# Self attention on one Trainium2 core: the mixing matmuls of two head groups in a row, at every second group

## The chip, the core and the metric

The kernel runs on one core of a Trainium2 chip. The core has TensorE (matrix products, its results go to PSUM, eight banks here), VectorE, ScalarE and GpSimd for elementwise work, and SyncE (SP), which starts DMA transfers. Each engine works through its own list of instructions in order and waits on semaphores that others raise. The metric is the device time of one execution in microseconds (us), the median of several runs.

## The reference

Three layers with a residual each, on x of 4 x 256 tokens x 256 features: a cross attention to a context of 4 x 4096 tokens, a causal self attention with 16 heads of 16 features, and a soft mixture of experts. The change is in the self attention:

```python
qkv = hidden_states @ c_attn_w + c_attn_b
q, k, v = jnp.split(qkv, 3, axis=-1)                 # 16 heads of 16
scores = jnp.einsum('bhqd,bhkd->bhqk', q, k) / jnp.sqrt(jnp.float32(hd))
scores = jnp.where(causal[None, None], scores, mask_value)
attn = jax.nn.softmax(scores, axis=-1)               # three heads also weighted by token region
...
out = jnp.einsum('bhqk,bhkd->bhqd', attn, v)
out = out.transpose(0, 2, 1, 3).reshape(B, S, D)
out = out @ c_proj_w + c_proj_b
```

## The kernel before

The function `self_attention` runs over 16 groups: 4 batch entries (b) times 4 groups (g) of 4 heads. Group G is 4 b + g. The order on each engine is written out by hand; there is no scheduler. What each engine does for a group:

- TensorE, `score(G, part)`: three banks of scores. Part 0 holds the first 128 queries of the four heads, parts 1 and 2 the second 128 queries of two heads each, with a product of the identity and the causal mask added (L1231 and L1235 for part 0, L1239 and L1241 for the others). Each bank is used again for the next group, so `score` waits until ScalarE has read it.
- VectorE, `maxima` (L1450): the negated row maxima of a part. `invert_sums` (L1458): the reciprocals of the row sums.
- ScalarE, `exps`: the exponentials with their sums, part 0 in L1378, parts 1 and 2 in L1384.
- GpSimd, `normalise` (L1128, L1131): the exponentials times the reciprocals. It also copies the values into a padded layout, `pad_values` (L1122).
- TensorE, `transpose(G)`: twelve transpositions of the attention weights into three banks (L1252, L1253, L1257).
- ScalarE, `transposed` (L1391), and VectorE, `transposed` (L1463): the copies of these banks into the buffer `pT`, one by ScalarE and two by VectorE. `pT` has two halves, used by turns.
- TensorE, `mix(G)`: the weights times the values, eight matmuls of 32 columns (the profile counts sixteen), L1269 and L1272, into the bank `psO`; two groups share one half of it.
- ScalarE, `output` (L1395): after each second group the copy of a half of `psO`. TensorE, `project_out(b)` (L1281): after each fourth group the output projection of a batch entry. VectorE, `add_output` (L1560 to L1573) and `normed` (L1507): its sum, the statistics and the norm for the next layer.

On TensorE the loop runs over the groups with the scores ahead: turn i has parts 1 and 2 of group i + 2, `transpose(i)`, part 0 of group i + 3, and `mix(i - 1)`. In the first turns stand the late query, key and value projections too (`project_qk`, L1184, and `project_v`, L1191), in turns 5, 9 and 13 `project_out`, in the last two the transpositions for the next layer (`transpose_normed`, L1289). VectorE and ScalarE have loops of the same shape: parts 1 and 2 of group i + 2, the copies of the transpositions of group i, part 0 of group i + 3. `transpose(i)` waits for `normalise` of its group and for the copies of group i - 1; `mix(i)` waits for the copies of group i.

Of the kernel before, what the change touches and what calls it, by code (L numbers as in the profile page):

```python
# [45 lines left out]
def at_least(eng, sem, value):  # L46

    if not isinstance(value, int) or value > 0:
        eng.wait_ge(sem, value)
# [980 lines left out]
def self_attention(nc, x_sb, x_stats, x_mv, x_ve, x_rstd, ident, kept, more, qk_dram, phi_dram):  # L1030
    MASKED = -3.0e38
    GROUPS = B * NG
    LAST = B - 1
    AHEAD = 4
    with ExitStack() as st:  # L1035
# [3 lines left out]
        def sem(name):  # L1039
            return st.enter_context(nc.semaphore(name))  # L1040
# [45 lines left out]
        v_mm, values_v, vpad_g = sem("v2_mm"), sem("values_v"), sem("vpad_g")  # L1086
# [93 lines left out]
        def _(pe):  # L1180
            def project_qk(s):
                rows, tokens = qk_stage(s)
                for c in range(DH):
                    last = nc.tensor.matmul(psX[:], w_qkv[:, c, rows * P:(rows + 1) * P], hT[:, c, tokens],  # L1184
                                            start=c == 0, stop=c == 1)
                last.then_inc(qk_mm, 1)

            def project_v(s):
                for t in range(2):
                    for c in range(DH):  # L1190
                        last = nc.tensor.matmul(bank[V_BANK[s]][:, t * D:(t + 1) * D],  # L1191
                                                hT[:, c, (2 * s + t) * P:(2 * s + t + 1) * P], w_qkv[:, c, 2 * D:3 * D],
                                                start=c == 0, stop=c == 1)
                last.then_inc(v_mm, 1)
# [22 lines left out]
            def transpose_second():  # L1217
                pe.wait_ge(h_v, TT + QT * B)
                for c in range(DH):
                    for q in range(QT):  # L1220
                        last = nc.tensor.transpose(psX[:, c * S + q * P:c * S + (q + 1) * P],
                                                   kept.h2[:, QT * (LAST % 2) + q, c * P:(c + 1) * P], ident[:])
                last.then_inc(h2T_mm, 1)

            def score(G, part):
                g = G % NG
                to = psS[part]
                at_least(pe, exp_a, 2 * GH * (G - 1) + HEADS_DONE[part] if G else 0)
                if part == 0:
                    for h in range(GH):  # L1230
                        nc.tensor.matmul(to[:, h * P:(h + 1) * P], queries_at(G, g * GH + h, 0, P), keys_at(G, g * GH + h, P),  # L1231
                                         start=h == 0, stop=False)
                    if G == 0:
                        pe.wait_ge(consts_g, 2)
                    last = nc.tensor.matmul(to[:], ident_bf[:], causal[:].unsqueeze(1).broadcast_to([P, GH, P]), start=False, stop=True)  # L1235
                else:
                    for i in range(2):
                        head = g * GH + 2 * (part - 1) + i
                        nc.tensor.matmul(to[:, i * S:(i + 1) * S], queries_at(G, head, P, P), keys_at(G, head, S),  # L1239
                                         start=i == 0, stop=False)  # L1240
                    last = nc.tensor.matmul(to[:].rearrange("p (h k) -> p h k", h=2)[:, :, P:S], ident_bf[:],  # L1241
                                            causal[:].unsqueeze(1).broadcast_to([P, 2, P]), start=False, stop=True)
                last.then_inc(s_mm, 1)

            def transpose(G):
                g = G % NG
                pe.wait_ge(norm_g, 2 * G + 2)
                at_least(pe, pT_a, G)
                at_least(pe, pT_v, 2 * G)
                for h in range(GH):  # L1250
                    to = psT[h // 2][:, (h % 2) * S:(h % 2 + 1) * S]
                    nc.tensor.transpose(to[:, 0:P], eA[:, g, h, :], ident[:])  # L1252
                    last = nc.tensor.transpose(to[:, P:S], eB[:, g, h, 0:P], ident[:])  # L1253
                    if h % 2:
                        last.then_inc(t_mm, 1)
                for h in range(GH):
                    last = nc.tensor.transpose(psT[2][:, h * P:(h + 1) * P], eB[:, g, h, P:S], ident[:])  # L1257
                last.then_inc(t_mm, 1)

            def mix(G):  # L1260
                b, g = G // NG, G % NG
                half = g // 2
                if g % 2 == 0:
                    pe.wait_ge(vpad_g, 8 * b + 4 * half + 4)
                    at_least(pe, o_a, DH * b + half)
                pe.wait_ge(pT_a, G + 1)
                pe.wait_ge(pT_v, 2 * G + 2)
                for h in range(GH):
                    nc.tensor.matmul(psO[h * CG:(h + 1) * CG, half * S:(half + 1) * S], v_pad[:, 0, g * GH + h, :],  # L1269
                                     pT[:, g % 2, h // 2, (h % 2) * S:(h % 2 + 1) * S], start=g % 2 == 0, stop=False)  # L1270
                for h in range(GH):
                    last = nc.tensor.matmul(psO[h * CG:(h + 1) * CG, half * S + P:(half + 1) * S], v_pad[:, 1, g * GH + h, :],  # L1272
                                            pT[:, g % 2, 2, h * P:(h + 1) * P], start=False, stop=g % 2 == 1)
                last.then_inc(av_mm, 1)

            def project_out(b):
                pe.wait_ge(o_a, DH * (b + 1))
                for q in range(QT):
                    t = QT * b + q
                    for c in range(DH):  # L1280
                        last = nc.tensor.matmul(psX[:, q * D:(q + 1) * D], oT[:, c, t * P:(t + 1) * P], w_proj[:, c, :],  # L1281
                                                start=c == 0, stop=c == 1)
                last.then_inc(out_mm, 1)

            def transpose_normed(b):
                pe.wait_ge(xh_v, QT * (b + 1))
                for c in range(DH):
                    for q in range(QT):
                        last = nc.tensor.transpose(psS[b][:, c * S + q * P:c * S + (q + 1) * P],  # L1289
                                                   h_nat[:, QT * b + q, c * P:(c + 1) * P], ident[:])  # L1290
                last.then_inc(xhT_mm, 1)
# [15 lines left out]
            for i in range(GROUPS):  # L1307
                if i + 2 < GROUPS:
                    score(i + 2, 1)
                    score(i + 2, 2)  # L1310
                if i == 0:
                    pe.wait_ge(attT_a, B)
                    pe.wait_ge(values_v, 2)
                    pe.wait_ge(xadd_v, QT * B)
                transpose(i)
                if i == 0:
                    transpose_second()
                if i + 3 < GROUPS:
                    if i == 5:
                        for s in (4, 5):  # L1320
                            pe.wait_ge(rows_in[s], 16 * NPART)
                        pe.wait_ge(frows_v, 10)
                    if i == 7:
                        for s in (6, 7):
                            pe.wait_ge(rows_in[s], 16 * NPART)
                    score(i + 3, 0)
                if i == 1:
                    pe.wait_ge(rest_v, 5)
                    project_qk(5)
                    pe.wait_ge(values_v, 3)  # L1330
                if i:
                    mix(i - 1)
                if i == 0:
                    pe.wait_ge(h2T_a, B)
                    project_qk(4)
                if i in (1, 2):
                    pe.wait_ge(rest_v, i + 5)
                    project_qk(i + 5)
                if i == 3:
                    pe.wait_ge(rest_v, 8)  # L1340
                    project_v(3)
                if i == 5:
                    pe.wait_ge(values_v, 4)
                    project_out(0)
                if i == 9:
                    pe.wait_ge(out_v, 1)
                    project_out(1)
                if i == 13:
                    pe.wait_ge(out_v, 2)
                    project_out(2)  # L1350
                if i >= GROUPS - 2:
                    pe.wait_ge(exp_a, 2 * GH * GROUPS)
                    transpose_normed(i - GROUPS + 2)
            mix(GROUPS - 1)
            pe.wait_ge(out_v, 3)
            project_out(LAST)
# [868 lines left out]
```

## Time and profile before

| | us |
|---|---|
| median of 3 runs (551.38 to 552.09) | 551.5 |
| span of the profiled execution | 551.2 |
| TensorE matmuls busy | 531.2 (96%) |
| VectorE busy | 361.7 (66%) |
| ScalarE busy | 363.7 (66%) |
| GpSimd busy | 361.6 (66%) |

The span is the time from the first to the last instruction of one execution. The self attention lies between about 257 and 351 us of it. The busy shares are means over the whole program, whose stages differ. A matmul's end is modelled, so that successive matmuls overlap in the rows: what one costs is read from the start of the next.

### The profile page before, as it was taken

Reading aid. Unit: us, or ns where it says so; the run is one execution under the profiler, and the core shown is the slowest. Engines: PE = TensorE matmul, PEld = TensorE weight load, DVE = VectorE, ACT = ScalarE, POOL = GpSimd, SP = SyncE. Lnnn points to the kernel's source line nnn. Section 1 sums busy time; section 2 is a strip of 40 time slices with the busy share of each in tenths; the row PEclk is TensorE's granted clock in tenths of the full one; section 3 lists DMA queues with packets and bytes.
Section 4 is the critical chain, followed back from the end, with each engine's and each line's share of the span. In section 5 each row is a group of like instructions: output and inputs, shape, how many; then the busy total and the mean of one; then the engine's idle time right before and its main releaser. Section 6 shows DMA issues by size and latency. Waiting matters only on the chain. (4 is left out here: it accounts for less than half of the span.)

```text
span 551.2 us, 9406 instructions
## 1 busy us (share of the span) xinstructions
PE 531.2 (96%) x3280; PEld 414.9 (75%) x3280; DVE 361.7 (66%) x736; ACT 363.7 (66%) x1016; POOL 361.6 (66%) x282
## 2 busy tenths in 40 slices
PE   8989899999999999999989898999999999899998
PEld 8767788888888888877756665555655887688897
DVE  2795344556454445454778898698999998698330
ACT  3435856746665775883688887359999895766320
POOL 2765989568685794863758876146465899788500
DMA  8563373774744634247329800400000733978110
GB/s 294 173 229 125 119 278 110 225 274 169 268 159 168 230 116 153 77 114 171 60 86 190 222 1 1 140 15 1 1 1 1 134 96 106 346 238 262 45 49 29
DMA packets 38669, 75.45 MB, mean 137 GB/s; under 512 B 3408, under 2 KB 27360, under 8 KB 37728
## 3 DMA queue, kind: packets, MB, share of 16 engines
q1 hardware_dynamic: 36864, 68.57, 40.6%
q10 hardware_dynamic: 1760, 6.30, 3.2%
q8 instruction: 26, 0.43, 0.3%
q14 instruction: 19, 0.16, 0.1%
HBM read 68.56 MB, written 6.30 MB: 136 GB/s over the span
## 5 line engine op out<-in xcount | busy, mean ns | idle before, releaser
L392 POOL TENSOR_TENSOR ctxT_lo<-front,ctxT_hi 128x1024 fp32r<-128x1024 f32 x32 | 76.7, 2405 | 46.1 <-ACT ctxT_hi L705 46.0
L505 PE MATMUL ps<-ctx_both,pT_hi 128*128 128x512 f32 x256 | 94.0, 408 | 0.0
L397 POOL TENSOR_TENSOR ctx_both<-ctx_in,ctx_both 128x1024 fp32r<-128x1024 f32 x32 | 76.5, 2395 | 14.6 <-ACT ctx_both L710 14.6
L509 PE MATMUL ps<-ctx_both,pT_lo 128*128 128x256 f32 x256 | 71.2, 280 | 0.0
L1823 PE MATMUL ps<-front,turned 128*128 128x512 f32 x128 | 59.7, 593 | 0.3 <-PEq L1035 0.3
L877 DVE TENSOR_SCALAR_CACHE_REDUCE first<-ps,qbk 128x512 f32<-128x512 f32 x32 | 24.0, 750 | 54.2 <-PE ps L487 54.1
L729 ACT CAST pT_hi<-ps 128x512 fp32r<-128x512 f32 x64 | 34.2, 590 | 35.9 <-PE ps L498 35.8
L505 PEld LDWEIGHTS ps<-ctx_both,pT_hi 128*128 128x128 f32 x256 | 48.1, 188 | 10.3
L885 DVE TENSOR_TENSOR pT_lo<-ps,pT_hi 128x512 fp32r<-128x512 f32 x64 | 41.2, 685 | 20.9 <-ACT pT_hi L729 20.8
L482 PE MATMUL ps<-ctxT_hi,qk_hi 128*128 128x512 f32 x128 | 51.6, 403 | 0.6 <-POOL ctxT_lo L392 0.5
L1968 ACT ACTIVATE comb<-comb,cneg 128x64 f32<-128x64 f32 x128 | 51.0, 420 | 0.0
L482 PE MATMUL ps<-ctxT_lo,qk_hi 128*128 128x512 f32 x128 | 50.3, 393 | 0.0
L509 PEld LDWEIGHTS ps<-ctx_both,pT_lo 128*128 128x128 f32 x256 | 48.3, 189 | 0.2
L705 ACT CAST ctxT_hi<-front 128x1024 fp32r<-128x1024 f32 x32 | 33.7, 1057 | 12.4 <-DMA front<-in_ctx_turned_dram 7.7
L1759 POOL TENSOR_TENSOR comb<-comb,cinv 128x512 f32<-128x512 f32 x32 | 40.6, 1285 | 0.8 <-DVE cinv L2086 0.8
L487 PE MATMUL ps<-ctxT_hi,qk_lo 128*128 128x512 f32 x128 | 39.7, 391 | 0.0
L1823 PEld LDWEIGHTS ps<-front,turned 128*128 128x128 f32 x128 | 24.1, 190 | 19.4 <-issue 17.9
L1746 POOL TENSOR_TENSOR more<-more,dinv 128x512 f32<-128x512 f32 x24 | 25.1, 1052 | 19.5 <-DVE dinv L2073 19.5
L1875 PE MATMUL ps<-y_hi,comb_lo 128*128 128x256 f32 x128 | 36.1, 282 | 0.0
L1131 POOL TENSOR_TENSOR eB<-eB,rinv 128x1024 f32<-128x1024 f32 x16 | 30.3, 1896 | 8.4 <-DVE rinv L1458 8.4
L498 PEld LDWEIGHTS ps<-ident,wide 128*128 128x128 f32 x256 | 29.3, 141 | 8.4 <-ACT wide L720 3.8
L498 PE MATMUL ps<-ident,wide 128*128 128x128 f32 x256 | 33.6, 274 | 2.0 <-ACT wide L720 1.8
(263 smaller groups left out, 1438.0 us busy)
## 6 DMA issues: line engine op xcount, KB each, us to landing
front<-in_ctx_turned_dram SPq DMA_DIRECT2D x32, 512.0 KB, 4.6
ctx_in<-in_ctx_dram SPq DMA_DIRECT2D x32, 512.0 KB, 3.5
back<-in_L_ffn_expert_w_dram SPq DMA_DIRECT2D x11, 1024.0 KB, 5.5
turned<-in_L_ffn_expert_w_dram SPq DMA_DIRECT2D x5, 1024.0 KB, 7.0
phi_piece<-in_phi_turned_dram ACTq DMA_DIRECT2D x8, 512.0 KB, 7.2
phi_less_dram<-phi_piece ACTq DMA_DIRECT2D x4, 512.0 KB, 3.5
front<-phi_less_dram SPq DMA_DIRECT2D x1, 2048.0 KB, 14.5
front<-in_L_ffn_expert_b_dram SPq DMA_DIRECT2D x4, 512.0 KB, 9.5
```

The lines of the kernel that those rows point to most:

```text
L392: nc.gpsimd.tensor_tensor(ctxT_lo[:, n % RING, :, :], turned_in[:, n % SLOTS, :, :], ctxT_hi[:, n % RING, :, :].bitcast(F32), ALU.subtract ...
L397: nc.gpsimd.tensor_tensor(ctx_both[:, m % RING, :, 1, :], by_tile(m), ctx_both[:, m % RING, :, 0, :].bitcast(F32), ALU.subtract).then_inc( ...
L482: nc.tensor.matmul(pS[q][:], qk_hi[:, dh, q * P:(q + 1) * P], k[:, n % RING, dh, :], start=dh == 0 and k is ctxT_hi, stop=False)
L487: last = nc.tensor.matmul(pS[q][:], qk_lo[:, dh, q * P:(q + 1) * P], ctxT_hi[:, n % RING, dh, :], start=False, stop=dh == DH - 1)
L498: last = nc.tensor.transpose(to[q][:, j * P:(j + 1) * P], probs[:, c % 2, q, j * P:(j + 1) * P], ident[:])
L505: nc.tensor.matmul(pO[q][:], pT_hi[:, c % 2, q, j * P:(j + 1) * P], ctx_both[:, m % RING, j, :, :].rearrange("p k d -> p (k d)"), start=c ...
L509: return nc.tensor.matmul(pO[q][:, 0:D], pT_lo[:, c % 2, q, j * P:(j + 1) * P], ctx_both[:, m % RING, j, 0, :], start=False, stop=c == NCH ...
L885: nc.vector.tensor_tensor(pT_lo[:, c % 2, q, :], probs_banks(c)[q][:], pT_hi[:, c % 2, q, :].bitcast(F32), ALU.subtract).then_inc(probsTlo ...
L1759: nc.gpsimd.tensor_tensor(part, part, cinv[:, c, :].unsqueeze(1).broadcast_to([P, EB, NS]), ALU.mult).then_inc(cmul_g, 1)
L1823: last = nc.tensor.matmul(psL[u % 4][:], hT[:, c, t * P:(t + 1) * P], phiT[:, c, cols], start=c == 0, stop=c == DH - 1)
L1875: last = nc.tensor.matmul(psY[t], comb_lo[:, t, cols], y_hi[:, s, :], start=False, stop=s == ST - 1, skip_group_check=True)
L1968: nc.scalar.activation(column, column, ACT.Exp, bias=cneg[:, c, p:p + 1], accum_out=csum[:, c, p:p + 1]).then_inc(cslot_a, 1)
```

## The change

In an odd turn no mixing matmul is left. In an even turn from 2 on, `mix(i - 2)` and `mix(i - 1)` stand one behind the other between part 2 of the scores and `transpose(i)`; the last two groups' stand behind the loop. The wait for the third values goes to turn 2, ahead of the first mixing. No other engine's list changes.

```diff
+                if i == 2:
+                    pe.wait_ge(values_v, 3)
+                if i and i % 2 == 0:
+                    mix(i - 2)
+                    mix(i - 1)
                 transpose(i)
...
                     project_qk(5)
-                    pe.wait_ge(values_v, 3)
-                if i:
-                    mix(i - 1)
...
+            mix(GROUPS - 2)
             mix(GROUPS - 1)
```

TensorE at the end of turn 1 and in turn 2, before. L1184 is a query or key projection, L1239 and L1241 are the score parts 1 and 2, L1252 and what follows the transpositions, L1231 and L1235 the next group's part 0:

```order
L1235 MATMUL ps<-causal,ident_bf 128x512
L1184 MATMUL ps<-turned,w_qkv 128x512 x2
L1269 MATMUL ps<-pT,v_pad 32x256 x4
L1272 MATMUL ps<-pT,v_pad 32x128 x4
L1184 MATMUL ps<-turned,w_qkv 128x512 x2
L1239 MATMUL ps<-back,front 128x256 x2
L1241 MATMUL ps<-causal,ident_bf 128x2x128
L1239 MATMUL ps<-back,front 128x256 x2
L1241 MATMUL ps<-causal,ident_bf 128x2x128
L1252 MATMUL ps<-ident,eA 128x128
```

The same place now:

```order
L1235 MATMUL ps<-causal,ident_bf 128x512
L1184 MATMUL ps<-turned,w_qkv 128x512 x4
L1239 MATMUL ps<-back,front 128x256 x2
L1241 MATMUL ps<-causal,ident_bf 128x2x128
L1239 MATMUL ps<-back,front 128x256 x2
L1241 MATMUL ps<-causal,ident_bf 128x2x128
L1269 MATMUL ps<-pT,v_pad 32x256 x4
L1272 MATMUL ps<-pT,v_pad 32x128 x4
L1269 MATMUL ps<-pT,v_pad 32x256 x4
L1272 MATMUL ps<-pT,v_pad 32x128 x4
L1252 MATMUL ps<-ident,eA 128x128
```

The block of group 0 went from between the two projections of turn 1 to behind the scores of turn 2, with the block of group 1 behind it.

TensorE from the end of turn 5 to the transpositions of turn 6, before, with the first output projection (L1281):

```order
L1235 MATMUL ps<-causal,ident_bf 128x512
L1269 MATMUL ps<-pT,v_pad 32x256 x4
L1272 MATMUL ps<-pT,v_pad 32x128 x4
L1281 MATMUL ps<-w_proj,h1T 128x256 x4
L1239 MATMUL ps<-more 128x256 x2
L1241 MATMUL ps<-causal,ident_bf 128x2x128
L1239 MATMUL ps<-more 128x256 x2
L1241 MATMUL ps<-causal,ident_bf 128x2x128
L1252 MATMUL ps<-ident,eA 128x128
```

The same place now:

```order
L1235 MATMUL ps<-causal,ident_bf 128x512
L1281 MATMUL ps<-w_proj,h1T 128x256 x4
L1239 MATMUL ps<-more 128x256 x2
L1241 MATMUL ps<-causal,ident_bf 128x2x128
L1239 MATMUL ps<-more 128x256 x2
L1241 MATMUL ps<-causal,ident_bf 128x2x128
L1269 MATMUL ps<-pT,v_pad 32x256 x4
L1272 MATMUL ps<-pT,v_pad 32x128 x4
L1269 MATMUL ps<-pT,v_pad 32x256 x4
L1272 MATMUL ps<-pT,v_pad 32x128 x4
L1252 MATMUL ps<-ident,eA 128x128
```

The block ahead of the projection is gone, and two stand ahead of the transpositions of turn 6.

TensorE at turn 14, with the last output projection of the loop ahead, now (before, L1281 had one block ahead of it, and the transpositions followed it directly):

```order
L1281 MATMUL ps<-w_proj,h1T 128x256 x4
L1269 MATMUL ps<-pT,v_pad 32x256 x4
L1272 MATMUL ps<-pT,v_pad 32x128 x4
L1269 MATMUL ps<-pT,v_pad 32x256 x4
L1272 MATMUL ps<-pT,v_pad 32x128 x4
L1252 MATMUL ps<-ident,eA 128x128
```

The blocks of groups 12 and 13 stand ahead of the transpositions of group 14; group 13's stood behind them.

## Rows read from the trace of the kernel before

**Rows 1.** Waits, 257 to 352 us: who waited for whom, total us, times, longest.

```profile
ACT eA L1378 <- DVE nmax L1450: 7.5, 12, 2.8
ACT eB L1384 <- DVE nmax L1450: 5.6, 10, 1.1
DVE nmax L1450 <- PE ps L1241: 4.6, 3, 2.4
```

**Rows 2.** Order of time, TensorE, turns 2 and 3: start us, us, engine, line, operation, shapes.

```profile
285.08 0.27 PE L1252 MATMUL ps<-ident,eA 128*128 128x128 f32 x1
...
286.62 0.38 PE L1235 MATMUL ps<-causal,ident_bf 128*128 128x512 bf16 x1
286.93 0.64 PE L1269 MATMUL ps<-pT,v_pad 128*32 128x256 f32 x8
...
287.71 1.99 PE L1184 MATMUL ps<-turned,w_qkv 128*128 128x512 f32 x4
289.54 0.38 PE L1239 MATMUL ps<-back,front 96*128 96x256 bf16 x2
```

**Rows 3.** Order of time, VectorE, turns 2 and 3; in brackets idle time before it.

```profile
286.87 1.27 DVE L1463 COPY pT<-ps 128x512 f32<-128x512 f32 x2
...
288.15 0.66 DVE L1450 TENSOR_REDUCE nmax<-ps 128x4 f32<-128x512 f32 x1
290.07 0.69 DVE L1450 TENSOR_REDUCE nmax<-ps 128x2 f32<-128x512 f32 x1 [1.26 <-PE ps L1241]
```

**Rows 4.** Order of time, ScalarE, the first exponential of group 5's part 0.

```profile
288.89 0.39 ACT L1378 ACTIVATE eA<-ps,nmax 128x128 f32<-128x128 f32 x1
```

**Rows 5.** Order of time, TensorE, turns 5 and 6.

```profile
301.70 0.39 PE L1231 MATMUL ps<-more 99*128 99x128 bf16 x4 [0.40 <-ACT eA L1378]
...
303.02 1.99 PE L1281 MATMUL ps<-w_proj,h1T 128*128 128x256 f32 x8
304.85 0.38 PE L1239 MATMUL ps<-more 99*128 99x256 bf16 x2
...
305.52 0.27 PE L1252 MATMUL ps<-ident,eA 128*128 128x128 f32 x1
```

**Rows 6.** Order of time, VectorE, turn 6.

```profile
305.38 0.69 DVE L1450 TENSOR_REDUCE nmax<-ps 128x2 f32<-128x512 f32 x1 [0.94 <-PE ps L1241]
...
306.69 1.28 DVE L1463 COPY pT<-ps 128x512 f32<-128x512 f32 x2
308.08 0.18 DVE L1458 RECIPROCAL rinv<-esum 128x4 f32<-128x4 f32 x1
308.17 0.66 DVE L1450 TENSOR_REDUCE nmax<-ps 128x4 f32<-128x512 f32 x1
```

**Rows 7.** Order of time, TensorE: part 2 of turn 8, transpositions of turn 10.

```profile
313.25 0.39 PE L1239 MATMUL ps<-more 96*128 96x256 bf16 x2 [0.41 <-ACT eB L1384]
...
323.59 0.27 PE L1252 MATMUL ps<-ident,eA 128*128 128x128 f32 x1
```

**Rows 8.** Order of time, VectorE: the copies of turns 8 and 10.

```profile
316.23 1.28 DVE L1463 COPY pT<-ps 128x512 f32<-128x512 f32 x2
...
325.64 1.28 DVE L1463 COPY pT<-ps 128x512 f32<-128x512 f32 x2
```

**Rows 9.** Order of time, TensorE, turn 14: the first transposition, then the block behind.

```profile
341.92 0.30 PE L1252 MATMUL ps<-ident,eA 128*128 128x128 f32 x1 [0.32 <-ACT pT L1391]
...
343.36 0.64 PE L1269 MATMUL ps<-pT,v_pad 128*32 128x256 f32 x8
```

**Rows 10.** Order of time, VectorE, turns 14 and 15.

```profile
343.03 1.29 DVE L1463 COPY pT<-ps 128x512 f32<-128x512 f32 x2 [1.47 <-PE ps L1253]
344.23 0.68 DVE L1560 TENSOR_TENSOR x_sb<-ps,x_sb 128x512 f32<-128x512 f32 x1
...
346.03 1.28 DVE L1463 COPY pT<-ps 128x512 f32<-128x512 f32 x2
```

**Rows 11.** Windows: busy us (and count) by engine, granted clock, DMA share, GB/s.

```profile
280.00:290.00 10.00, 8.68 (x70) 4.96 (x69) 5.58 (x12) 8.38 (x32) 6.53 (x6) 1.00 0.47 128
```

## The prediction

> **What bounds the kernel now.** I read the waits of the self attention first, then the order of time of each engine there, turn by turn. "Turn i" is one pass of the loop over the 16 head groups, T(i) its twelve transpositions, S0, S1 and S2 the three score parts, M(i) the mixing matmuls of group i. In the waits the large entries are not those of TensorE: ScalarE's exponentials wait for VectorE's row maxima 7.5 and 5.6 us, and VectorE's maxima wait for TensorE only 4.6 us, in three pieces [rows 1]. So the stage runs mostly on a loop of ScalarE and VectorE: exponentials, reciprocal, maximum, exponentials. TensorE is busy, but in an ordinary turn it waits for that loop: S2 at 313.25 came 0.41 us after TensorE was free, when ScalarE had emptied the bank [rows 7]. Only in a few turns is TensorE late for the loop: turns 2 and 3 (the maximum at 290.07 had waited 1.26 us for S1) [rows 3], turn 6 behind the first output projection (0.94 us at 305.38) [rows 6], and the end, where no new scores come and VectorE waited 1.47 us for T(14) [rows 10]. A change of TensorE's order is worth what it does there, and what it uses up of the slack elsewhere.
>
> **What the change does.** No matmul is added or taken away. One block M(i) costs 0.78 us (286.93 to 287.71) [rows 2]. In odd turns the block that stood behind S0 goes; in even turns two blocks stand between S2 and T(i), 1.56 us, and the block behind S0 goes. Seen from S1 of an even turn on: its scores come 0.78 us sooner in TensorE's order, its T(i) and the S0 behind it 0.78 us later, and from the next odd turn's S1 on nothing has moved. T(i) in an even turn moves by the whole 1.56 us where TensorE had been waiting ahead of S1 or S2 anyway, since then the block taken from there only lengthens a wait.
>
> Who needs what moved: the mixing results are read by ScalarE's copies of psO after blocks 1, 3, 5 and so on. These blocks now stand ahead of the transpositions of the same turn, so those copies, and GpSimd's filling of v_pad that waits for the same counts, get their release sooner, not later. The buffer pT has two halves; M(i-2) still stands ahead of T(i), so ScalarE and VectorE need no new wait to overwrite it. SP waits for scores alone and is not passed by anything. The wait for values 3 moves one turn later and had long been met. What is left is T(i): behind it stand on VectorE two copies, 1.28 us together [rows 6], and behind these the maximum of S0, which releases ScalarE.
>
> How late may T(i) be? Where VectorE waits for T (turn 14), its copies start 1.11 us after the first transposition (341.92, 343.03) [rows 9, 10]. So the slack of a turn is the start of its copies, less the start of T, less 1.11 us.
>
> Turn 2: 286.87 - 285.08 - 1.11 = 0.68 us [rows 2, 3]. S1 and S2 stood there unhindered behind a projection that waits for VectorE, so T(2) moves by the full 1.56 us, and the copies by 0.88 us. The maximum of group 5 (288.15) follows the copies directly, and ScalarE's exponentials of that group began 0.74 us after its start (288.89), without a wait between [rows 3, 4]. On TensorE the projection at 287.71 loses M(1) behind S0 and gains two blocks: 0.78 us later, and with it S1 at 289.54, for which the maximum at 290.07 had waited [rows 2, 3]. Both routes say the same: the loop is **0.87 us** late from here, and at VectorE and ScalarE I see no idle time up to turn 5 that this could use up.
>
> Turns 5 and 6: S0 of group 8 waits for ScalarE (301.70, idle 0.40) [rows 5], so it is 0.87 us late, at 302.57. Then M(4) is gone, so the output projection starts at 303.02 + 0.87 - 0.78 = 303.11, takes 1.83 us to S1 (304.85 before) and 0.67 us more to the end of S2 (305.52): 305.61. Here the delay is paid back. But now two blocks follow: T(6) at 307.17 instead of 305.52, 1.65 us later, and the slack is 306.69 - 305.52 - 1.11 = 0.06 us. The copies come 1.59 us later, the maximum behind them a little less (it followed 1.48 us after the start of copies that take 1.28 us, the rest was waiting for a reciprocal): at 308.28 + 1.28 + 0.09 = 309.65 instead of 308.17 [rows 5, 6]. The loop is **1.45 us** late from here; this takes the place of the 0.87 us and is not added to them.
>
> Turns 8 and 12: TensorE waits for ScalarE ahead of S2, so the scores stay and T moves. S2 at 313.25, 0.33 us for it (half of the 0.67 us above), 1.56 us of mixing, 1.11 us to the copies: 316.25, and the copies started at 316.23 [rows 7, 8]. Slack and displacement just cancel: **0**, and if I am off by a tenth of a microsecond a turn it shows. I take turns 4 and 12 as turn 8. Turn 10 stands behind an output projection like turn 6 (T moves by 1.56 - 0.78 = 0.78 us), but its slack is 325.64 - 323.59 - 1.11 = 0.94 us [rows 7, 8]: 0.
>
> Turn 14: T(14) waited for pT of group 13 (idle 0.32, ScalarE's copy) [rows 9]. M(13) needs the same copy and now stands ahead of T(14): 0.78 us that nothing covers. VectorE waits for T(14), then adds the third output and takes its statistics (344.23), then copies T(15) (346.03), and the last mixing and the last projection wait for that [rows 10]. M(14), now behind T(15), lies in the time of those copies. So **0.78 us**.
>
> Sum: 1.45 + 0 + 0.78 = 2.2 us. The profiled execution is 551.2 us of span, so 553.4; the median of the runs shown is 551.5, 0.3 more, which I add: **553.7 us**. What follows the stage starts when its last projection is out and moves as a whole.
>
> Bounds of the price of a pair: the trace shows no two blocks in a row. At most it is two of the single ones, 1.56 us. At least one entry is saved: the last score matmul started 0.31 us ahead of the block (286.62, 286.93) [rows 2]; even if all of this went, 1.25 us are left. I take 1.56, the nearest row; with 1.25 turn 6 costs 1.14 and the sum is 1.9. The trace has TensorE change from whole-array scores to 32-column mixing at each of these entries, and no row prices the change apart from the matmul in it. The Trainium skill, TensorEngine Tiling (Array Packing), section Tiling Modes (Key Properties), says that a change of tiling mode drains TensorE; by that rule the pair saves one such change, and the sum would lie nearer to the 1.9 us than to the 2.2.
>
> **The rivals.**
> Faster: the grouping saves eight changes between whole-array and 32-column matmuls, each at most the 0.31 us above, 2.5 us in all, and if TensorE's own work set the end of every turn, the time would be 549.0 us. This is what the Trainium skill's rule on draining (the page named above) would be worth at best. Against it: TensorE waits for ScalarE ahead of S2 in the ordinary turn [rows 7], and what it saves there lengthens a wait.
> Absorbed: the 0.87 and 1.45 us are used up later by waits that I take for part of the loop, and only turn 14 is left, 0.8 us: 552.3 us. For it: turns lengthened by VectorE's output statistics or by pads have idle time on ScalarE. Against it: that idle time waits for VectorE, which is itself late.
> Much slower: the slack of turns 4, 8, 10 and 12 doesn't hold, since it cancels by hundredths only, and each loses up to one whole block, 0.78 us: 2.2 + 3.1 = 5.3 us, 556.8 us. It decides once the copies of VectorE in turn 8 wait for T(8). Half of it is more likely than all.
> That the change doesn't do what it says is left out: the listing shows the new order on TensorE.
>
> **How the numbers follow.** The forecast, between 1.3 and 3.0 us slower, 0.55; more than that, 0.20; absorbed (0 to 1.1 us), 0.18; faster, 0.07. About 0.2% (1.1 us) is what a measurement here can tell from no change. Slower by more 0.77, within it 0.16, faster by more 0.07. For 8 in 10 I leave out the faster end and the upper half of the slow rival: 552.2 to 555.3 us.
>
> **What would show it.** In the profile after: VectorE's copies of pT in turn 6 wait for TensorE by over 1 us, and the maximum behind them comes about 1.4 us later than before; the same copies in turn 8 start with at most 0.1 us of waiting; TensorE's idle ahead of S1 and S2 in even turns grows by about 0.8 us; T(14) starts about 2.2 us later than before, with M(13) directly ahead; the self attention's last projection too, and after that both traces run at one distance. The forecast is wrong if a pair takes clearly less than 1.25 us, if TensorE's granted clock, 1.00 around turn 1 before [rows 11], falls in the gap of turn 1 that M(0) leaves, or if ScalarE and VectorE make up the 0.87 or 1.45 us within a turn or two.

## The result and the profile after

| | before | changed |
|---|---|---|
| median, us | 551.44 | 557.29 |
| lowest to highest, us | 551.38 to 552.09 | 556.93 to 558.28 |
| ratio, 95% interval | | 1.0100 (1.0085 to 1.0115) |
| mean granted TensorE clock of the profiled execution | 1.000 | 0.994 |
| first transposition of T(0) to the next layer's first matmul, us | 80.91 | 86.17 |

The changed kernel is 5.85 us slower; 2.2 were forecast. The reported times hold 1.8 us more than the span of the same execution (556.93 and 555.1), and the cross attention ahead came to its end 1.30 us sooner in this execution than in the profile of before, so spans of different executions don't compare to a microsecond. The last line of the table does: between T(0), ahead of the first moved block, and the end of the stage, the changed kernel needs 5.26 us more. Two rows of each kernel give it, by the order of time of TensorE. Before:

```profile
270.27 0.27 PE L1252 MATMUL ps<-ident,eA 128*128 128x128 f32 x1
...
351.18 2.38 PE L1823 MATMUL ps<-front,turned 128*128 128x512 f32 x5 [0.32 <-PEq L1035]
```

After:

```profile
268.97 0.27 PE L1252 MATMUL ps<-ident,eA 128*128 128x128 f32 x1
...
355.14 1.10 PE L1826 MATMUL ps<-front,turned 128*128 128x512 f32 x2 [0.32 <-PEq L1035]
```

In what follows "later" is counted from T(0), that is, the row after, less the row before, plus 1.30 us. VectorE's copies of pT after, in order of time (to be held against [rows 3, 6, 8, 10]), with the maximum behind those of turn 6:

```profile
286.45 1.29 DVE L1466 COPY pT<-ps 128x512 f32<-128x512 f32 x2 [0.78 <-PE ps L1253]
...
306.72 1.29 DVE L1466 COPY pT<-ps 128x512 f32<-128x512 f32 x2 [0.42 <-PE ps L1253]
...
308.01 0.66 DVE L1453 TENSOR_REDUCE nmax<-ps 128x4 f32<-128x512 f32 x1
...
317.72 1.29 DVE L1466 COPY pT<-ps 128x512 f32<-128x512 f32 x2 [1.56 <-PE ps L1253]
...
338.16 1.29 DVE L1466 COPY pT<-ps 128x512 f32<-128x512 f32 x2 [1.56 <-PE ps L1253]
...
346.99 1.29 DVE L1466 COPY pT<-ps 128x512 f32<-128x512 f32 x2 [2.23 <-PE ps L1253]
```

These are turns 2, 6, 8, 12 and 14. They come 0.88, 1.33, 2.79, 4.49 and 5.26 us later (turn 12 stood at 334.97 before). The maximum of turn 6 comes 1.14 us later, and from there to the copies of turn 8 there are 1.65 us more, to those of turn 12 another 1.70, to those of turn 14 another 0.77. Turns 8 and 12 were forecast at nothing. What happened there stands in the windows of the changed kernel: busy us and count by engine, then the granted clock, the DMA share, GB/s.

```profile
280.00:290.00 10.00, 8.70 (x74) 5.68 (x75) 5.34 (x10) 7.66 (x30) 7.28 (x7) 1.00 0.59 148
...
310.00:320.00 10.00, 8.01 (x74) 5.75 (x75) 7.28 (x19) 7.03 (x31) 6.22 (x10) 0.83 0.34 140
...
330.00:340.00 10.00, 7.94 (x74) 5.46 (x73) 7.28 (x19) 7.16 (x31) 6.21 (x10) 0.83 0.01 2
```

The granted clock is under 1.00 in the last two of these stretches. TensorE's order of time shows it in the length of single matmuls. The rows are the pair and the first transposition of turn 2, at full clock; the first output projection, in turn 5; then the end of turn 7 and turn 8, where the rows from 313.53 on are longer:

```profile
283.88 0.64 PE L1269 MATMUL ps<-pT,v_pad 128*32 128x256 f32 x8
284.34 0.40 PE L1272 MATMUL ps<-pT,v_pad 128*32 128x128 f32 x8
284.56 0.61 PE L1269 MATMUL ps<-pT,v_pad 128*32 128x256 f32 x8
284.99 0.40 PE L1272 MATMUL ps<-pT,v_pad 128*32 128x128 f32 x8
285.32 0.33 PE L1252 MATMUL ps<-ident,eA 128*128 128x128 f32 x1
...
301.67 1.89 PE L1281 MATMUL ps<-w_proj,h1T 128*128 128x256 f32 x8
...
310.36 0.38 PE L1231 MATMUL ps<-more 96*128 96x128 bf16 x4 [0.70 <-ACT eA L1381]
310.58 0.38 PE L1235 MATMUL ps<-causal,ident_bf 128*128 128x512 bf16 x1
312.18 0.39 PE L1239 MATMUL ps<-more 96*128 96x256 bf16 x2 [1.22 <-ACT eB L1387]
...
313.09 0.39 PE L1239 MATMUL ps<-more 96*128 96x256 bf16 x2 [0.41 <-ACT eB L1387]
313.32 0.28 PE L1241 MATMUL ps<-causal,ident_bf 128*128 128x256 bf16 x1
313.53 0.80 PE L1269 MATMUL ps<-pT,v_pad 128*32 128x256 f32 x8
...
314.50 1.10 PE L1269 MATMUL ps<-pT,v_pad 128*32 128x256 f32 x8
315.36 0.68 PE L1272 MATMUL ps<-pT,v_pad 128*32 128x128 f32 x8
315.96 0.48 PE L1252 MATMUL ps<-ident,eA 128*128 128x128 f32 x1
316.23 0.42 PE L1253 MATMUL ps<-ident,eB 128*128 128x128 f32 x1
```

A pair takes 1.44 us in turn 2 (283.88 to 285.32) and 2.43 us in turn 8 (313.53 to 315.96), a transposition there 0.42 instead of 0.27 us, and from T(8) to VectorE's copies there pass 1.76 us in place of 1.11. That is 0.99 + 0.65 = 1.64 us, the whole loss of the turn. TensorE had waited 0.70, 1.22 and 0.41 us shortly before; in the kernel before, the waits there were 0.22, 0.43 and 0.41 us, and M(6) stood in the middle of them.

### The profile page after: what moved, and what is told of

Same layout as the page of the kernel before. It is cut to its first block and busy times, and to the rows that moved or that the text cites. A ratio compares the mean times of both kernels' runs of the same rounds, so it can differ in the third digit from the quotient of the medians.

```text
span 555.1 us, 9406 instructions
## 1 busy us (share of the span) xinstructions
PE 532.0 (96%) x3280; PEld 417.4 (75%) x3280; DVE 362.0 (65%) x736; ACT 363.7 (66%) x1016; POOL 361.6 (65%) x282
```

## Experiments

The lengths are from T(0) to the next layer's first matmul, in the profiled execution of each run, less the 80.91 us of before. The clock is the mean over that execution. Every execution without a profile carries such a mean too, and the last column counts those at 0.999 or more, out of all. One stretch at the lower level takes about 0.003 off the mean: not8 and skip have 0.997 with one such stretch in the trace, the changed kernel 0.994 with two.

| run | length less before, us | clock | median, us | before beside it, us | ratio (95%) | executions at full clock |
|---|---|---|---|---|---|---|
| changed kernel | +5.26 | 0.994 | 557.29 | 551.44 | 1.0100 (1.0085 to 1.0115) | 0 of 4 |
| fill | +2.00 | 1.000 | 554.43 | 551.69 | 1.0047 (1.0032 to 1.0061) | 6 of 9 |
| split | +0.10 | 1.000 | 553.32 | 551.69 | 1.0024 (1.0009 to 1.0038) | 1 of 12 |
| not8 | +3.59 | 0.997 | 554.79 | 551.69 | 1.0047 (1.0032 to 1.0063) | 2 of 8 |
| skip | -0.06 | 0.997 | 551.59 | 551.69 | 0.9993 (0.9980 to 1.0006) | 1 of 10 |
| fill1 | +1.98 | 1.000 | 553.87 | 551.53 | 1.0039 (1.0025 to 1.0053) | 5 of 5 |
| split_fill | +0.06 | 1.000 | 551.69 | 551.53 | 1.0004 (0.9995 to 1.0012) | 11 of 11 |
| tail | +0.74 | 1.000 | 552.45 | 551.53 | 1.0016 (1.0005 to 1.0027) | 9 of 10 |
| one | -0.25 | 1.000 | 551.50 | 551.53 | 0.9999 (0.9988 to 1.0010) | 10 of 11 |

The first four experiments ran on one chip, the last four on another. The kernel before, run beside them, was at 0.997 in 3 of 28 executions on the first (554.27 to 554.58 us, where the median of the other 25 is 551.65) and in none of 27 on the second. So a lower clock, 2.7 us longer, happens in the kernel before too, though seldom; no trace shows its place.

A "hole" is the wait that a moved block leaves on TensorE.

### fill: work in the holes of turns 7 and 11

```diff
                     score(i + 3, 0)
+                if i in (7, 11):
+                    pe.wait_ge(out_v, i // 4)
+                    for _ in range(4):
+                        nc.tensor.matmul(psX[:], ident_bf[:], causal[:].unsqueeze(1).broadcast_to([P, GH, P]), start=True, stop=True)
```

> The changed kernel with four matmuls of the identity and the causal mask into the idle bank 3, behind S0 in turns 7 and 11, where M(6) and M(10) stood before. They add 0.9 us of TensorE's work in a wait of 1.2 us; nothing reads them. Theory (TensorE's clock falls because those blocks left a hole, and turns 8 and 12 lose 1.65 us each by it): granted clock 1.00 in turns 8 and 12, the pair of blocks back from 2.4 to 1.5 us, and 3.3 us less than the changed kernel, 554.0. Rival (two 32-column blocks in a row are slow there for another reason, the clock goes along with it): no less than 556.8. Second rival (what is put in the wait delays S1): over 557.3.

The same turn in its order of time on TensorE:

```profile
311.09 1.02 PE L1335 MATMUL ps<-causal,ident_bf 128*128 128x512 bf16 x4
312.47 0.39 PE L1239 MATMUL ps<-more 96*128 96x256 bf16 x2 [0.35 <-ACT eB L1391]
...
313.82 0.64 PE L1269 MATMUL ps<-pT,v_pad 128*32 128x256 f32 x8
...
315.25 0.33 PE L1252 MATMUL ps<-ident,eA 128*128 128x128 f32 x1
```

The pair takes 1.43 us, the clock stays at 1.00, and VectorE's copies of turn 8 start without a wait, as they did before the change:

```profile
316.38 1.29 DVE L1470 COPY pT<-ps 128x512 f32<-128x512 f32 x2
```

The pairs and their places are those of the changed kernel; only the holes are filled. So the 3.3 us of turns 8 and 12 come from the clock, and the clock fell because of the holes. A reason for the slow pairs in the pairs themselves falls. The median, 554.43, came out near the expected 554.0, with a spread from 553.07 to 555.57: six executions at full clock have a median of 554.01, the three at 0.997 one of 555.46.

### split: one block ahead of the transpositions, one behind

```diff
                 if i and i % 2 == 0:
                     mix(i - 2)
-                    mix(i - 1)
                 transpose(i)
...
                     project_qk(5)
+                if i and i % 2 == 0:
+                    mix(i - 1)
```

> The changed kernel with only M(i-2) ahead of the transpositions of an even turn; M(i-1) stands behind S0 as before. The hole at turns 7 and 11 stays, T(i) moves by one block in place of two. Theory (the loss is what T(i)'s displacement and its lower clock exceed the slack by): the clock falls in turns 8 and 12, their copies come 0.3 us late each, turn 2 costs 0.1, turn 6 and turn 14 nothing: 551.4 + 0.7 = 552.1. Rival (each fall of the clock costs its 1.65 us whatever the slack): 554.7 or more.

In the profiled execution the clock did not fall, though waits of 1.22 and 0.41 us stand ahead of turn 8's block, as in the changed kernel (its 0.70 us ahead of S0 is missing). TensorE at turn 8:

```profile
311.25 0.39 PE L1239 MATMUL ps<-more 96*128 96x256 bf16 x2 [1.22 <-ACT eB L1388]
...
312.16 0.39 PE L1239 MATMUL ps<-more 96*128 96x256 bf16 x2 [0.41 <-ACT eB L1388]
...
312.59 0.64 PE L1269 MATMUL ps<-pT,v_pad 128*32 128x256 f32 x8
313.05 0.40 PE L1272 MATMUL ps<-pT,v_pad 128*32 128x128 f32 x8
313.38 0.33 PE L1252 MATMUL ps<-ident,eA 128*128 128x128 f32 x1
```

The profiled execution is the only one of twelve at full clock. Six have 0.997, that is one fall, and a median of 552.93; five have 0.994, two falls, and a median of 554.12, against 551.83 for the profiled one. So the clock fell as expected, but a fall costs some 1.1 us here: more than the 0.3 of the theory (552.1) and less than the 1.65 of the rival (554.7); the median of all, 553.32, meets neither. Which holes these falls belong to isn't recorded. The hole of turn 1, 2.10 us, is left in this kernel as well, so the price of a fall in turn 8 or 12 alone is not shown.

At full clock the stage is only 0.10 us longer, with one block in place of two. In turn 2 T moves by 0.89 us, more than its slack of 0.68, and the copies come 0.23 us later; most of that comes back behind turn 6, as in the run one below. The copies of turns 8 and 12 come 0.11 us later, as those of turn 7 do, so these two turns add nothing.

### not8: pairs in turns 2, 4, 6, 10 and 14 alone

```diff
-                if i and i % 2 == 0:
+                if i in (2, 4, 6, 10, 14):
                     mix(i - 2)
                     mix(i - 1)
...
                     project_qk(5)
+                if i in (7, 8, 11, 12):
+                    mix(i - 1)
```

> The changed kernel with the old places in turns 7, 8, 11 and 12 alone; pairs stand in turns 2, 4, 6, 10 and 14. Theory: no fall of the clock; turns 2 to 6 cost 1.1 us together and turn 14 0.75, as read in the changed kernel's trace: 551.4 + 1.9 = 553.3. Rival (each of the seven even turns costs alike, 5.85 / 7 = 0.84 us): 551.4 + 4.2 = 555.6.

Turns 7, 8, 11 and 12 kept their clock, as expected. But the expectation had no fall at all, and here it fell in turn 1, at the 2.10 us of waiting that M(0) leaves between two projections. Order of time on TensorE:

```profile
276.72 1.98 PE L1184 MATMUL ps<-turned,w_qkv 128*128 128x512 f32 x4 [0.41 <-DVE qk_rest L1447]
280.80 3.66 PE L1184 MATMUL ps<-turned,w_qkv 128*128 128x512 f32 x4 [2.10 <-DVE qk_rest L1447]
```

The projection took 3.66 instead of 1.98 us, 1.68 more, and it is on the path (the maximum of turn 2 waits for the scores behind it). The length is 3.59 us over before; less 1.68, that is 1.91, where 1.9 were expected from the pairs. The two of eight executions at full clock say the same without a subtraction: 553.38 and 553.79 us, 1.7 and 2.1 above the 551.69 of before; the six at 0.997 have a median of 554.91. The changed kernel's profiled execution has the same hole at the same place, 2.10 us, and its clock stayed at 1.00 there (window 280 to 290 above). A hole lets the clock fall in some executions and not in others.

### skip: a hole, and no displaced transpositions

```diff
-                if i:
+                if i and i not in (7, 11):
                     mix(i - 1)
...
-                                     pT[:, g % 2, h // 2, (h % 2) * S:(h % 2 + 1) * S], start=g % 2 == 0, stop=False)
+                                            pT[:, g % 2, h // 2, (h % 2) * S:(h % 2 + 1) * S], start=g % 2 == 0 or G in (7, 11), stop=False)
+                if G in (7, 11):
+                    last.then_inc(av_mm, 1)
```

> The kernel before without the mixing of groups 6 and 10, which is left out; nothing else is moved. Less work, and the same hole in turns 7 and 11 as in the changed kernel. Theory (the hole makes the clock fall, the slack of turn 8 hides what it costs when T stays in its place): granted clock under 1 in turns 8 and 12, T(8) to its copies up to 0.65 us slower, time within 0.4 us of before, 551.4. Rival (the clock falls because of the pairs, not the hole): clock 1.00, time the same or less. Second rival (a fall costs its 1.65 us in any case): 554.7.

In turn 8 the clock held, but the waits there (0.68, 0.76 and 0.41 us) were not those of the changed kernel. In turn 12 they were (0.32, 1.29 and 0.41, against 0.35, 1.29 and 0.41), and there the clock fell. TensorE's order of time in turn 12, and the window:

```profile
329.85 0.39 PE L1239 MATMUL ps<-more 96*128 96x256 bf16 x2 [1.29 <-ACT eB L1386]
...
330.76 0.39 PE L1239 MATMUL ps<-more 96*128 96x256 bf16 x2 [0.41 <-ACT eB L1386]
...
331.28 0.45 PE L1252 MATMUL ps<-ident,eA 128*128 128x128 f32 x1
331.52 0.42 PE L1253 MATMUL ps<-ident,eB 128*128 128x128 f32 x1
```

```profile
331.00:334.50 3.50, 3.48 (x20) 3.03 (x17) 2.53 (x6) 3.15 (x16) 2.93 (x2) 0.52 0.00 0
```

No pair stands there, so it is the hole that lets the clock fall. And the fall costs nothing: VectorE's copies of turn 12 start at 333.74, 64.66 us after T(0) at 269.08, against 64.70 before (334.97 and 270.27), and the median is that of before. It was so in more than the profiled execution: nine of the ten are under full clock, the seven of them at 0.997 with a median of 551.49 us, and the one at full clock took 551.47. T(12) ran for longer, but it stood in its old place and had turn 12's whole slack, 1.34 us (copies at 334.97, T(12) at 332.52, 1.11 us between them at least), ahead of it. The 1.65 to 1.70 us of a fall in the changed kernel are thus not the price of the clock but of both together: displacement took the slack, and then each slow matmul counted.

### fill1: the hole of turn 1 too

```diff
                     project_qk(5)
+                    pe.wait_ge(values_v, 3)
+                    for _ in range(8):
+                        nc.tensor.matmul(psO[:], ident_bf[:], causal[:].unsqueeze(1).broadcast_to([P, GH, P]), start=True, stop=True)
```

> The kernel of the run fill with eight such matmuls more, into the still unused bank 7, in the hole of turn 1 (2.10 us of waiting between the two projections, which M(0) had stood in). Theory (the clock falls at a hole in some executions and not in others; the run not8 fell in turn 1, the run fill did not in its profile but may in others): no execution falls any more, the stage takes 2.0 us more than before as in fill's trace, the runs lie within 0.8 us of each other, median 551.7 + 2.0 = 553.7. Rival (the spread of fill, 553.07 to 555.57, comes from elsewhere): median 554.4, spread as in fill.

Median 553.87, five executions within 0.6 us (553.52 to 554.11), all at full clock, as expected. With every hole filled the changed order costs about the 2.2 us that the prediction had summed for it at full clock: 2.0 us by the stage, 2.3 by the medians.

### split_fill: split with the holes filled

> The kernel of the run split with the holes of turns 1, 7 and 11 filled in the same way. Split's profile shows a stage only 0.1 us longer than before and a clock of 1.00, its runs a median 1.6 us above before. Theory (in the other executions the clock fell at a hole): median within 0.5 us of before, 551.8, runs close together. Rival (what split loses lies outside the clock): median 553.3 again.

Median 551.69, no measurable difference from before, runs from 551.43 to 552.55. All eleven executions are at full clock, where eleven of split's twelve were not. So the 1.6 us that split lost in the median went with the holes; which hole it was in which execution stays open. The two runs are of different chips, but the clock of the kernel before differs far less between these (3 of 28 and none of 27).

### tail: M(13) ahead of T(14), alone

```diff
+                if i == 14:
+                    mix(i - 1)
                 transpose(i)
...
-                if i:
+                if i and i != 14:
                     mix(i - 1)
```

> The kernel before with one move: M(13) ahead of T(14) instead of behind it. Theory: both wait for ScalarE's copy of group 13, so the whole block delays T(14), VectorE's copies, the sum of the third output, and all that follows by 0.75 us; clock 1.00; 551.7 + 0.75 = 552.4. Rival (the last mixing waits for something else): 551.7.

The stage is 0.74 us longer, the median 0.9 (552.45, where 552.4 was expected; one of ten executions, 554.87, is at 0.997). M(13) now waits for ScalarE's copy, and the whole block delays T(14) (341.92 in [rows 9], where T(14) itself had waited for it):

```profile
340.01 0.64 PE L1269 MATMUL ps<-pT,v_pad 128*32 128x256 f32 x8 [0.28 <-ACT pT L1393]
340.47 0.40 PE L1272 MATMUL ps<-pT,v_pad 128*32 128x128 f32 x8
340.80 0.33 PE L1252 MATMUL ps<-ident,eA 128*128 128x128 f32 x1
```

### one: M(4) alone, from behind S0 to ahead of T(6)

```diff
+                if i == 6:
+                    mix(i - 2)
                 transpose(i)
...
-                if i:
+                if i and i != 5:
                     mix(i - 1)
```

> The kernel before with one move: M(4) goes from behind S0 in turn 5 to ahead of T(6), so that the first output projection and S1 of turn 6 come 0.8 us sooner and T(6) as before. In split's trace the step from turn 5 to turn 7 gained 0.2 us. Theory: the stage is 0.2 us shorter, 551.5, less than the measurement tells, but to be read in the trace; clock 1.00. Rival: no gain, as T(6) and its copies stay where they are.

The stage is 0.25 us shorter in the trace: the scores of turn 6 come sooner and T(6) no later. The median, 551.50, is that of before; a gain of 0.05% can't be told by the times. Of the two moves tried alone it is the one that gained something, and it leaves a block ahead of an even turn's transpositions where TensorE was itself the late one.

## Why the prediction was wrong

- **What bounds the stage**: right. Where T(i) kept within its slack, nothing was lost: in split_fill T(8) comes 0.77 us later and its copies 0.07, as late as those of turn 7.
- **The price of a pair at full clock**, between 1.25 and 1.56 us: right, 1.44 (turn 2). T(2) moved by 1.54 us in all (285.32 after, 285.08 before), entry included. The Trainium skill, TensorEngine Tiling (Array Packing), section Tiling Modes (Key Properties), has a change of tiling mode drain TensorE; the trace agrees in so far as a pair took 0.12 us less than two single blocks of 0.78.
- **Turn 2**: forecast 0.87, came 0.88 us at the copies and 0.82 from turn 3 on. But the two routes did not "say the same": the second by its own figures gave 0.78, and the maximum of turn 3 that waits for S1 came only 0.61 us later (289.38 after, 290.07 before).
- **Turns 5 and 6**: forecast 1.45, came 1.14 us. The subtraction behind the forecast was off too: 309.65 - 308.17 is 1.48. The projection started 0.05 us sooner than before (301.67, 303.02 in [rows 5]) where I had 0.09 later: it followed S0 by 0.22 us, where the block had followed it by 0.31, so the block that goes takes its entry with it. S1 followed the projection by 1.72 us instead of 1.83. T(6) was 1.37 us late instead of 1.65. The maximum lost some of its waiting for the reciprocal besides, 0.19 us less late than the copies ahead of it. The sign for this step missed: the copies of turn 6 wait 0.42 us for TensorE, not over 1, because VectorE was itself late: the maximum ahead of them (305.64 after, 306.11 in the trace of before) still carried 0.83 us, so the delay was paid back on TensorE only.
- **Turns 8 and 12**: this is the step that failed. "S2 at 313.25, 0.33 us for it (half of the 0.67 us above), 1.56 us of mixing, 1.11 us to the copies: 316.25" and so "0". All of these are durations at a granted clock of 1.00, and the sign for the step, copies that start with at most 0.1 us of waiting, missed with 1.56. I carried them into a turn from which the change had just taken the work that stood in the waits. There the pair took 2.43 and the way to the copies 1.76 us, 1.65 and 1.70 us lost in the two turns. With the holes filled (fill) the same step came to 0.0 in turn 8 (copies 1.15 us later there, 1.14 in turn 7) and to under 0.1 up to turn 12, so the arithmetic of the slack was right at the clock that it assumed.
- **Turn 14**: forecast 0.78, came 0.77 us, and 0.74 alone (tail).
- **The clock**: named among what would make the forecast wrong, but for turn 1, without a price and outside the rivals. It can fall there (not8), and it costs 1.68 us there; in the changed kernel's profile it fell in the two other holes.
- **The rival "much slower"** gave 556.8 us and had as its mark that "the copies of VectorE in turn 8 wait for T(8)". They did, for 1.56 us. Its mechanism, slack that doesn't hold by hundredths at full clock, was not the one (fill), so that its time lies near the measured one is chance.

Summed: 1.14 + 1.65 + 1.70 + 0.77 = 5.26 us, against 1.45 + 0 + 0 + 0.78 forecast. Of the 5.85 us between the medians 0.6 are not in this profile. Of the four executions one had a clock of 0.991 and the longest time, 558.28, the others 0.994, so a third fall in some executions is likely; its place wasn't seen.

## What to carry to other kernels

Work on an engine that waits is not free to take away: a block that stands in TensorE's waits can be what keeps its clock up. When a change gathers small pieces of work out of several waits into one place, look at the waits it leaves, one after another, and cost the matmuls behind them at both levels of the clock. And a duration belongs to the clock it was read at: before adding it to a sum, ask whether the change alters what the engine did just ahead.

## What the runs showed of the hardware that was not expected

The granted clock went from 1.00 to its lower level after waits that were each short: 0.70, 1.22 and 0.41 us from turn 7 to turn 8 of the changed kernel, and 1.29 and 0.41 us in skip. In skip's window 331.0 to 334.5 it was 0.52 in the mean, so most of the time at the lower of the two levels, 1.2 GHz; a transposition took 0.42 instead of 0.27 us. In the kernel before, with waits of 0.22, 0.43 and 0.41 us and a block of 0.78 us among them, the profile shows 1.00 throughout. The Trainium skill, TensorE: Matmul & The Clock Gate, section A second HAM failure mode: psum-queue depth-cycling, describes a case of this kind: frequent small idle times between groups of matmuls, as banks are handed round, make the clock swing. The traces here agree, with no single wait over 1.3 us in these two places.

The same hole acted differently from execution to execution: the 2.10 us of turn 1 lowered the clock in not8's trace and not in the changed kernel's. The waits of 1.29 and 0.41 us ahead of the block or the transpositions of turn 12 lowered it in the traces of the changed kernel and of skip, and not in split's, where the first transposition has its full rate:

```profile
329.99 0.39 PE L1239 MATMUL ps<-more 96*128 96x256 bf16 x2 [1.29 <-ACT eB L1388]
...
330.90 0.39 PE L1239 MATMUL ps<-more 96*128 96x256 bf16 x2 [0.41 <-ACT eB L1388]
...
332.12 0.33 PE L1252 MATMUL ps<-ident,eA 128*128 128x128 f32 x1
```

The Trainium skill, TensorE: Matmul & The Clock Gate, section What's actually happening, says that what the gate looks at runs on by itself and isn't tied to the kernel's start, so that the place of a transition varies; the traces agree in so far as the same waits act differently, and don't show why. So one profile with a clock of 1.00 doesn't show that a hole is harmless: split's did, and the clock was under it in the eleven other executions, with a median 1.6 us above that of before.
